# Linear attention on one Trainium2 core: VectorE's convolution taps moved ahead of the rotary step of q

### What does this kernel compute?

```python
def _L0_attn_ref(x, w_dw, w_pw, w_qkv, w_o, w_gate, b_gate, ln_g, ln_b, ...):
    xp = jnp.pad(x, ((0, 0), (2, 0), (0, 0)))
    y = xp[:, 0:Tv] * w_dw[:, 0] + xp[:, 1:Tv + 1] * w_dw[:, 1] + xp[:, 2:Tv + 2] * w_dw[:, 2]
    x = x + jnp.einsum('btd,ed->bte', y, w_pw)
    qkv = jnp.einsum('btd,ed->bte', x, w_qkv).reshape(Bv, Tv, 3, H, Dh)
    q, k, v = (qkv[:, :, 0], qkv[:, :, 1], qkv[:, :, 2])
    q = _apply_rope(q, sin, cos)
    k = _apply_rope(k, sin, cos)
    q_phi = jax.nn.elu(q) + 1.0
    k_phi = jax.nn.elu(k) + 1.0
    kv_prefix = jnp.cumsum(k_phi[..., :, None] * v[..., None, :], axis=1)
    k_prefix = jnp.cumsum(k_phi, axis=1)
    num = jnp.einsum('bthd,bthdm->bthm', q_phi, kv_prefix)
    denom = jnp.sum(q_phi * k_prefix, axis=-1, keepdims=True)
    attn = jnp.einsum('btd,ed->bte', (num / (denom + 1e-06)).reshape(Bv, Tv, d), w_o)
    delta = x - jnp.concatenate([x[:, :1], x[:, :-1]], axis=1)
    gate = jax.nn.sigmoid(jnp.einsum('btd,ed->bte', delta, w_gate) + b_gate)
    x = x + gate * attn
    ...
```

### What does the change do?

In the step of a chunk, VectorE's call of `taps` for the next chunk stands ahead of the rotary step of q instead of between the rotary steps of q and k. In the first chunk it also moves ahead of the last weight's low part.

```diff
@@ -992,11 +992,11 @@
                         weight_lo(n)
                 else:
                     mix(i - 1, 1 - par)
+                if not last:
+                    taps(i + 1, 1 - par)
                 rope(i, q, 0, first)
                 if first:
                     weight_lo(WO)
-                if not last:
-                    taps(i + 1, 1 - par)
                 rope(i, k, 1, first)
                 dve.wait_ge(s["exq_step"], 2 * i + 2)
                 if first:
```

### What does the profiler show before the change?

How to read it: one execution, slowest core, us unless ns; L and a number is a source line. 1 busy time by engine, 2 the same in 40 slices (tenths; PEclk the granted TensorE clock), 3 DMA queues, 4 the chain that set the end, 5 groups by cost and what they waited for, 6 DMA issues and landing times.

```text
span 2657.2 us, 35910 instructions
## 1 busy us (share of the span) xinstructions
PE 2536.3 (95%) x13984; PEld 2058.0 (77%) x13984; DVE 1173.9 (44%) x1966; ACT 841.4 (32%) x1396; POOL 52.8 (2%) x30
## 2 busy tenths in 40 slices
PE   6999978998969999999999999999999999999999
PEld 3667667887857788888888888888888887777777
DVE  6545457878764433334333333333343334643322
ACT  3333243333336322222222222222222223432221
POOL 0000011011000000000000000000000000000000
PEclk9999989999978999999999999999999999999999
DMA  8556420000022100000000000000000000000001
GB/s 345 231 198 244 161 70 9 9 17 10 9 70 68 44 0 36 32 32 0 32 36 32 0 32 32 36 0 32 32 32 0 36 32 32 1 32 15 17 16 47
DMA packets 28160, 139.91 MB, mean 53 GB/s; under 512 B 4336, under 2 KB 4592, under 8 KB 18864
## 3 DMA queue, kind: packets, MB, share of 16 engines
q1 hardware_dynamic: 28080, 138.76, 13.8%
HBM read 130.36 MB, written 8.39 MB: 52 GB/s over the span
## 4 chain that ended last, share of the span: by engine, by line
PE 67%; DVE 1%; ACT 1%; issue 1%; SPq 0%; DMA 0%; DVEq 0%; ACTq 0%
PE ff_ps_up L83 11%; PE ff_ps_up L81 11%; PE ff_ps_up L82 11%; PE ff_ps_down L81 11%; PE ff_ps_down L82 11%; PE ff_ps_down L83 11%; PE ff_ps_up L1221 1%; PE ff_ps_up L1257 1%; PE ff_ps_up L1228 0%; DVE ff_stats L1463 0%; PE ff_ps_down L1228 0%; ACT ff_hid L1357 0%; DVE x_res L1590 0%; DMA ff_hid<-x_scratch 0%; DVE ff_hid L1485 0%
## 5 line engine op out<-in xcount | busy, mean ns | idle before, releaser
L1386 ACT ACTIVATE ff_hid<-ff_ps_up,ff_up_bias 128x512 f32<-128x512 f32 x320 | 220.2, 688 | 1192.6 <-PE ff_ps_up L83 959.2
L1549 DVE TENSOR_TENSOR ff_hid_lo<-ff_hid,ff_hid_hi 128x512 fp32r<-128x512 f32 x320 | 221.6, 693 | 765.2 <-ACT ff_hid_hi L1387 765.2
L81 PE MATMUL ff_ps_up<-r_hi,ff_up_hi 128*128 (+1 forms) x1280 | 516.2, 403 | 0.3 <-DVE ff_share L1498 0.3
L83 PE MATMUL ff_ps_up<-r_hi,ff_up_lo 128*128 (+1 forms) x1280 | 509.3, 398 | 0.0
L82 PE MATMUL ff_ps_up<-r_lo,ff_up_hi 128*128 (+1 forms) x1280 | 508.5, 397 | 0.0
L81 PE MATMUL ff_ps_down<-ff_down_hi,ff_hid_hi 128*128 128x512 f32 x1280 | 505.0, 395 | 0.0
L83 PE MATMUL ff_ps_down<-ff_down_hi,ff_hid_lo 128*128 128x512 f32 x1280 | 498.9, 390 | 0.0
L82 PE MATMUL ff_ps_down<-ff_down_lo,ff_hid_hi 128*128 128x512 f32 x1280 | 498.8, 390 | 0.0
L1602 DVE SCALAR_TENSOR_TENSOR x_res<-ff_ps_down,ff_share_by,x_res 128x512 f32 (+1 forms) x256 | 181.1, 751 | 259.7 <-PE ff_ps_down L83 258.0
L83 PEld LDWEIGHTS ff_ps_up<-r_hi,ff_up_lo 128*128 128x128 f32 x1280 | 242.6, 190 | 58.5
L82 PEld LDWEIGHTS ff_ps_up<-r_lo,ff_up_hi 128*128 128x128 f32 x1280 | 242.8, 190 | 56.7
(11 more groups left out here) (230 smaller groups left out, 2849.8 us busy)
## 6 DMA issues: line engine op xcount, KB each, us to landing
xa_ctxT<-ctxT SPq DMA_DIRECT2D x16, 2056.0 KB, 7.8
passing<-up_w SPq DMA_DIRECT2D x20, 1024.0 KB, 4.8
passing<-down_w SPq DMA_DIRECT2D x20, 1024.0 KB, 6.9
passing<-ctxN SPq DMA_DIRECT2D x8, 2048.0 KB
xa_ctxN<-ctxN SPq DMA_DIRECT2D x8, 2048.0 KB
passing<-attn_w SPq DMA_DIRECT2D x6, 1024.0 KB, 5.1
x_res<-x SPq DMA_DIRECT2D x4, 1024.0 KB, 12.3
x_scratch<-la_xn SPq DMA_DIRECT2D x8, 512.0 KB, 2.8
```

The lines of the kernel that those rows point to most:

```text
L81: pe.matmul(out, w_hi, m_hi, start=first, stop=False)
L83: return pe.matmul(out, w_lo, m_hi, start=False, stop=last)
L1386: act.activation(hid[:, f % 2 if mixed else f, :], bank[:], func, bias=bias)
L1549: dve.tensor_tensor(hid_lo[:, f, :], hid[:, f % 2 if mixed else f, :], hid_hi[:, f, :].bitcast(F32), ALU.subtract).then_inc(s["hid_done"], 1)
```

### How long did it take before?

| what | value |
|---|---|
| time, median of 3 runs | 2655.35 us (2654.16 to 2655.42) |
| profiled execution | 2658.98 us, span 2657.2 us |
| TensorE busy | 2536.3 us, 95% of the span |
| VectorE busy | 1173.9 us, 44% |
| ScalarE busy | 841.4 us, 32% |
| GpSimd busy | 52.8 us, 2% |
| mean granted TensorE clock | 0.980 of full speed |
| from 638 to 686 us (one chunk, about): TensorE, VectorE, ScalarE, GpSimd busy | 44.56, 38.36, 17.78, 5.55 us |
| GpSimd's share of the cosine product of q, first chunk | from 384.32 us, 2.96 us long |

### Faster or slower?

Slower: a run takes 0.66% more time than it did.

The kernel after took 2672.14 us (median of 6), the kernel before 2654.76 us (median of 6, timed beside it): slower by 17.4 us, ratio 1.0066 with a 95% interval of 1.0051 to 1.0081. The forecast was 2664.3 us, 2660 to 2668.5.

A forecast was written before the change was run, and what follows sets the result against it. The prediction took short TensorE waits for VectorE's features of k and q to bound each chunk. Delays of 1.3 us in seven chunks, 9.1 us, gave 2664.3 us, range 2660 to 2668.5; slower had chance 0.84.

The forecast's parts named there:

- The path: In each chunk, TensorE waits for VectorE's features of k and q, so delaying VectorE's rotary steps delays the scores.
- The overhang: Ahead of q's rotary step on VectorE: taps from 683.23 last 3.27 us, to 686.5, starting it about 1.05 us later.
- The second cost: VectorE's cosine product, started inside GpSimd's share, may be held until about 687.6, some 1.8 us late instead of 1.05.
- a part would come back in later steps: After q's delayed rotary step, part of the some 1.8 us is recovered, so 1.3 us is taken for each chunk.
- The count: Over the attention, seven chunks have taps to move, each costing 1.3 us: 9.1 us.

### Why the time went up, and by more than forecast

The main cause: VectorE's taps now run into GpSimd's cosine product of q. One of the eight taps is held until that product ends (2.04 us for it, where a tap takes 0.46 to 0.47), so in five of seven chunks the taps last 4.86 us instead of 3.27, and the rotary step of q starts late. In the first of the five the hold is not new, only moved: before, the cosine product on VectorE was held there. The copy of k, the rotary step of k and TensorE's scores all wait for it. With GpSimd's product put behind the taps, and the rest of the change kept, the taps took 3.28 us again and the kernel 2662.3 us instead of 2672.1. The slowdown fell from 17.4 to 7.9 us, so 9.5 us go with the collision, the falls of TensorE's clock that it brought included. With TensorE's wait also filled with matmuls that nothing reads, so that its clock stayed at 1.00 in all six middle chunks of the traced execution, the kernel took 2658.9 us: 3.4 us more are gone, and the 4.5 us that remain go with the taps' reaching past the copy of q.

- *The path was right.* The prediction said that TensorE's wait for k's features would grow with every delay on VectorE, and that nothing is won between the rotary steps because ScalarE copies k only behind the exponentials of q. The wait grew from 1.9 to 4.2 us in four of the six middle chunks, and VectorE idles 3.13 us for the copy of k in the slot that the taps left. With only four of the eight taps moved ahead, VectorE idled 1.61 us there and the time stayed (2655.1 beside 2654.4 us).
- *The overhang was right.* The prediction worked out that the taps reach 1.05 us past the copy of q. With GpSimd's product behind the taps TensorE's wait was 2.9 us instead of 1.9, and with that wait filled as well a delayed chunk took 0.9 to 1.3 us more: +4.5 us in all.
- *The second cost was mis-sized, and put on the wrong instruction.* The prediction saw that VectorE could be held beside GpSimd, but for the short cosine product behind the taps, worked out 1.8 us late for both costs together, and took 1.3 us a chunk because a part would come back in later steps. It was a tap that was held, since GpSimd starts when q is copied (442.78 us in chunk 1) while the taps run (440.47 to 445.33). Beside the product no tap stands in the trace before; beside GpSimd's memset, which reads nothing, the taps of the first chunk took their usual 3.27 us. The rotary step of q came out 2.36 us late: 1.05 of overhang and 1.59 of the held tap, less some 0.25 because the later sine product no longer meets GpSimd. Nothing more came back: TensorE's wait grew by 2.3 us. The Trainium skill, "SBUF — State Buffer", section "SBUF: two separate sides", has the rule by which it is the tap: of a VectorE instruction with two inputs in SBUF and a GpSimd instruction that reads SBUF, the one that starts first blocks the other for its whole length. The tap reads two tensors in SBUF, and its 2.04 us beside the product agree.
- *The count was wrong the other way.* Seven chunks were counted. The prediction took the chunk near 690 us for all. In two of the seven TensorE stands some 1.5 us at the loop's jump, q comes later, the taps end before it (3.28 us, none held), and nothing is delayed.
- *One term was missing: TensorE's clock.* The prediction put nothing for it. Before, the granted clock was 1.00 through the six middle chunks. After, it fell to 0.50 around the end of the 4.2 us wait, that is to 1.2 GHz, and a chunk took 1.1 to 2.1 us more than its longer wait accounts for. With that wait filled with matmuls but the collision left in, two chunks with the same remaining wait of 2.4 us took 52.33 us at 1.00 and 54.01 us with a fall, 1.4 us of it beside the lower clock and 0.3 at the loop's jump. With GpSimd's product behind the taps, chunks with the same wait of 2.9 us grew by 0.8 to 0.9 us at 1.00 and by 2.0 to 2.1 us with a fall. The sum over the attention: 2.5 us in the first chunk, 9.2 us of longer waits (4 x 2.3), and 7.4 us that go with the lower clock (6.1 us in these four chunks, 1.3 us in a fifth), together 19.1 us. The Trainium skill, "TensorE: Matmul & The Clock Gate", Part 1, describes these two levels and a fall to the lower one when the engine stands idle, and the 0.50 agrees.

The forecast was 7 x 1.3 = 9.1 us. The sum of the stretches is 19.1 and the medians differ by 17.4; the difference of 1.7 us lies within the 7 us by which the untouched part behind the attention varies between executions. What decides whether the clock falls behind a given wait stays open: behind 2.4 us it fell in two chunks of one run and not in two others, and with four of the eight taps moved it fell in two chunks behind 1.9 us. One execution of each kernel was traced, so how often it falls in others is not shown.

### What carries over to other kernels?

Before work is moved into an engine's idle time, look for when its input is there and when the next work is due: of 5.14 us of idle time only 2.2 us could be used by taps of 3.27. Then look at what the other engines run in that stretch: VectorE work with two SBUF inputs beside a GpSimd product can cost most of that product (here a tap lost 1.59 us to a product of 1.91). And where TensorE already stands in short waits, price a longer wait at more than its length, for the clock may fall behind it.

### What did the runs show of the hardware?

- VectorE's tap, 0.46 us alone, took 2.04 us when GpSimd's product had started first, and ended 0.26 us after it (444.95 and 444.69 us). The other seven taps of that chunk kept their usual length, and so did all eight beside GpSimd's memset in the first chunk before (3.27 us).
- In the profiled executions the granted clock fell around the end of a wait of 4.2 us in all four chunks that had one, of 2.9 us in two of four, of 2.4 us in two of four; with 1.9 us it fell in none of the six middle chunks of the kernel before, in one of two of the kernel after, in neither of two with GpSimd's product behind the taps, and in two of six with four of the eight taps moved. A chunk with a fall was 1.0 to 2.1 us longer than its wait accounts for. After such a fall it was at 1.00 again within about 10 us in the windows read.
